# A transformer layer with 4-bit weights: q, k and v weights on ScalarE's DMA queue, a store moved ahead of a load, two GpSimd passes moved to the end of a loop

**Trace summary.** One profiled execution on the slowest core, in us unless ns is written; L12 is line 12 of the kernel. 1 busy time (PEld: TensorE's weight loads), 2 busy tenths in 40 slices (PEclk: granted clock), 3 DMA queues, 4 the chain that ended last, 5 costly groups with the idle time before them and its releaser, 6 DMA issues.

```text
span 117.2 us, 2281 instructions; the slowest of 8 cores (115.7 to 117.2 us)
## 1 busy us (share of the span) xinstructions
PE 106.7 (91%) x858; PEld 61.6 (53%) x858; DVE 92.2 (79%) x182; ACT 51.9 (44%) x93; POOL 41.8 (36%) x40
## 2 busy tenths in 40 slices
PE   5924988999998999999999799997999999999991
PEld 2302877844443444444444244364555566989980
DVE  5329999999999999999999999999799742203041
ACT  5417666322543332233434324679469853231310
POOL 7753713450535555444329438162000000402200
PEclk9999599999999999999999999999999999999999
DMA  2789938735689155897526920000000000000022
GB/s 74 160 211 296 256 65 206 247 73 127 160 92 349 52 134 115 146 217 211 105 62 127 303 59 0 0 6 2 6 0 6 0 0 0 6 0 0 6 88 91
DMA packets 10691, 11.88 MB, mean 101 GB/s; under 512 B 1368, under 2 KB 6936, under 8 KB 10680
## 3 DMA queue, kind: packets, MB, share of 16 engines
q1 hardware_dynamic: 10680, 11.74, 40.1%
HBM read 9.73 MB, written 1.97 MB: 100 GB/s over the span
## 4 chain that ended last, share of the span: by engine, by line
PE 57%; DVE 25%; issue 8%; DMA 5%; SPq 1%; ACT 1%; DVEq 0%
PE bank L795 24%; PE bank L986 17%; DVE bits L605 6%; DMA xs<-in_x 5%; PE bank L935 4%; DVE W L626 4%; PE bank L884 3%; PE bank L876 3%; PE bank L915 3%; DVE x_space L578 3%; DVE qk_space L635 3%; DVE W L620 2%; PE bank L956 2%; DVE mx L660 2%; PE bank L940 1%
## 5 line engine op out<-in xcount | busy, mean ns | idle before, releaser
L795 PE MATMUL bank<-xT,W 128*128 128x512 f16 x192 | 43.7, 379 | 0.0
L392 POOL TENSOR_TENSOR W<-inter,W 128x512 f16<-128x512 f32 x16 | 22.2, 1386 | 29.2 <-ACT W L468 29.2
L795 PEld LDWEIGHTS bank<-xT,W 128*128 128x128 f16 x192 | 18.7, 98 | 20.7 <-DVE inter L679 0.2
L986 PE MATMUL bank<-W 128*128 128x256 f16 x192 | 24.7, 273 | 0.0
L463 ACT ACTIVATE gel<-bank 128x512 f32<-128x512 f32 x16 | 9.5, 596 | 26.6 <-PE bank L795 26.6
L986 PEld LDWEIGHTS bank<-W 128*128 128x128 f16 x192 | 17.5, 98 | 4.2 <-issue 1.9
L660 DVE TENSOR_REDUCE mx<-bank 128x2 f32<-128x512 f32 (+1 forms) x24 | 15.4, 682 | 0.0
L486 ACT ACTIVATE qk_space<-bank 128x512 f32<-128x512 f32 x24 | 13.1, 595 | 4.5 <-DVE bank L687 4.5
L468 ACT ACTIVATE W<-inter 128x512 f16<-128x512 f32 x16 | 10.0, 625 | 7.0 <-DVE inter L679 6.9
L605 DVE TENSOR_SCALAR bits<-code 128x512 int32<-128x512 int32 x24 | 12.8, 573 | 0.0
L687 DVE TENSOR_TENSOR bank<-bank,mask_sb 128x256 f32<-128x256 f32 (+1 forms) x24 | 11.1, 515 | 1.8 <-PE bank L915 1.7
(11 more groups left out here) (73 smaller groups left out, 105.1 us busy)
## 6 DMA issues: line engine op xcount, KB each, us to landing
code<-in_codes SPq DMA_DIRECT2D x12, 256.0 KB, 6.8
scale<-ws_scales SPq DMA_DIRECT2D x10, 256.0 KB, 6.5
stack<-qk_space SPq DMA_DIRECT2D x4, 256.0 KB, 5.6
w_space<-in_qkv_wT SPq DMA_DIRECT2D x3, 256.0 KB, 6.4
ks<-stack SPq DMA_DIRECT2D x12, 64.0 KB, 2.5
qs<-stack SPq DMA_DIRECT2D x12, 64.0 KB, 2.4
xs<-in_x SPq DMA_DIRECT2D x2, 256.0 KB, 4.5
out<-res SPq DMA_DIRECT2D x4, 128.0 KB, 1.7
```

The source lines that it names most:

```text
L392: nc.gpsimd.tensor_tensor(inter16(n, 1), inter32(n), inter16(n, 0), ALU.subtract).then_inc(inter_low, 1)
L795: last = mm(dst, lhs(a, pl), rhs(a, pr), start=start and n == 0, stop=stop and n == len(terms) - 1, skip_group_check=True)
L986: last = mm(out_sums(s4, tail), inter16(n, pl)[:, s4 // 2, (s4 % 2) * P:(s4 % 2 + 1) * P], W[:, par, pr, cols], start=n == 0 and s4 % 2 == ...
```

**Starting point.**

| what | value |
|---|---|
| time, median of 2 runs (from, to) | 120.55 us (119.25 to 121.86) |
| profiled execution: its own time / its span | 119.36 us / 117.2 us |
| spans of the 8 cores | 115.7 to 117.2 us |
| busy: TensorE, VectorE, ScalarE, GpSimd | 91%, 79%, 44%, 36% |
| transfers on the one hardware queue | 11.74 MB, 40.1% of 16 engines |

**Reference program.**

```python
xn = layernorm(x)                                   # x: 16 x 256 x 256, f32
qkv = xn @ qkv_w.T + qkv_b                          # 16 heads of 16
q, k = q * emb, k * emb                             # emb: table of sin and cos
attn = softmax(where(causal, q @ k.T / 4, -inf))
a = (attn @ v) @ out_w.T + out_b
Wg, Wu, Wd = LUT[nibbles] * scales                  # 2048 hidden, a scale for each 32 weights
f = (gelu_tanh(xn @ Wg.T) * (xn @ Wu.T)) @ Wd.T
return x + a + f
```

**Change tried.** On SyncE's queue the loads of the weights of q, k, v and of the table are gone; ScalarE issues them on its own queue ahead of its first work. The store of the high part of sequence 0's q and k goes ahead of the codes of slice 3, and the scales of slice 3 go between the two stack loads. On GpSimd the low part of the output weights and the sum of x and the output bias move from tiles 13 and 11 of the loop to behind it. On VectorE the statistics of the second half of x go behind the first half's normalisation and the low part of q's weights.

```diff
@@ SyncE
             load_x(1)
-            for third in range(2):
-                cols = slice(third * C, (third + 1) * C)
-                sp.dma_start(wqkv_in[:, :, cols], qkv_wT[:, :, cols]).then_inc(wqk_loaded[third], 16)
             load_codes(0)
             sp.dma_start(qb[:, :], qkv_b).then_inc(qb_in, 16)
-            sp.dma_start(emb_sb[:, :], emb).then_inc(emb_in, 16)
-            sp.dma_start(wqkv_in[:, :, 2 * C:3 * C], qkv_wT[:, :, 2 * C:3 * C]).then_inc(wv_loaded, 16)
             load_codes(1)
...
             load_scales(2)
-            load_codes(3)
-            load_scales(3)
             sp.wait_ge(qk_high, 1)
             store_stack(0, 0)
+            load_codes(3)
             sp.wait_ge(qk_low[0], 2)
             store_stack(0, 1)
             load_stack(0, 0)
+            load_scales(3)
             load_stack(0, 1)
@@ GpSimd
                 if n >= 1:
                     low_of_inter(n - 1)
-                if n == 13:
-
-                    pool.wait_ge(wo_high, 1)
-                    nc.gpsimd.tensor_tensor(wo[:, :, 1, :], wo_in[:, :, :], wo[:, :, 0, :], ALU.subtract).then_inc(wo_low, 1)
-                if n == 11:
-
-                    pool.wait_ge(ob_in, 16)
-                    for tt in range(SUB):
-                        pool.wait_ge(x_low[tt], 1)
-                    nc.gpsimd.tensor_tensor(xs[:, :, :], xs[:, :, :], ob[:, :].unsqueeze(1).broadcast_to([P, SUB, C]),
-                                            ALU.add).then_inc(xres_ready, 1)
             low_of_inter(NTILES - 1)
+            pool.wait_ge(wo_high, 1)
+            nc.gpsimd.tensor_tensor(wo[:, :, 1, :], wo_in[:, :, :], wo[:, :, 0, :], ALU.subtract).then_inc(wo_low, 1)
+            pool.wait_ge(ob_in, 16)
+            for tt in range(SUB):
+                pool.wait_ge(x_low[tt], 1)
+            nc.gpsimd.tensor_tensor(xs[:, :, :], xs[:, :, :], ob[:, :].unsqueeze(1).broadcast_to([P, SUB, C]),
+                                    ALU.add).then_inc(xres_ready, 1)
             low_of_att(0)
@@ ScalarE
+            def load_w(third, loaded):
+                cols = slice(third * C, (third + 1) * C)
+                act.dma_start(wqkv_in[:, :, cols], qkv_wT[:, :, cols]).then_inc(loaded, 16)
+
+            load_w(0, wqk_loaded[0])
+            load_w(1, wqk_loaded[1])
+            load_w(2, wv_loaded)
+            act.dma_start(emb_sb[:, :], emb).then_inc(emb_in, 16)
             act.wait_ge(warm_filled, 1)
@@ VectorE
             stats_of_x(0)
             moments_of_x(0)
-            stats_of_x(1)
             high_of_x(0)
             all_of_x(0)
             high_of_x(1)
+            all_of_x(1)
             low_of_x(0)
-            all_of_x(1)
+            low_of_wqkv(0, wqk_high, 1, wqk_low)
+            stats_of_x(1)
             moments_of_x(1)
-            low_of_wqkv(0, wqk_high, 1, wqk_low)
             low_of_wqkv(1, wqk_high, 2, wqk_low)
             for tt in range(2, SUB):
                 high_of_x(tt)
+            for tt in range(2, SUB):
                 all_of_x(tt)
             code_bits(0)
```

**Estimate beforehand.** It took VectorE's chain to bound the head, stack landing the store, and GpSimd's pass the code shifts; -1.6 - 0.3 - 1.0 + 0.5 = -2.4 us gave 117.0 (profiled) or 118.2 (median), forecast 117.6 us, range 115.7 to 119.9.

**After the run.** New time over old: 1.045, so slower.

The changed kernel takes 125.15 us (median of 11 runs, 124.06 to 126.14) against 119.55 us for the kernel before (median of 10 runs): 1.045 times as long, interval 1.041 to 1.049, which is 5.4 us. In some executions half of the chip runs at a lower clock, and such runs are left out of the ratio. Its profiled execution took 124.70 us, with a span of 122.7 us on the slowest core.

The account below looks back on a forecast made before the run.

Parts of the forecast that it names:

- the one on the store: Store of q and k's stack: with slice 3 behind it, the scores' operands come sooner, an estimated 0.3 us gained.
- The head: Start of the kernel: VectorE normalises x's first half earlier and q's weights come sooner, so TensorE projects sooner; 1.6 us gained.
- TensorE hardly waited: At the scores: TensorE hardly waited for their operands, the reason given for a store gain of only 0.3 us.
- The delay of x's first half: Head: the weights on a second queue share the transfer engines with x, delaying its first half an estimated 0.6 us.
- Both waits must shorten: Head: VectorE's 3.14 us for x's second half and ScalarE's 2.65 us for q's weights must shorten for earlier projection.
- The GpSimd passes: Passes moved behind the loop: TensorE's 0.97 us idle goes, 1.0 us gained; later code shifts held, 0.5 us back.
- the 0.5: After about 80 us: code shifts held up to 2.36 us, partly filled by down products; an estimated 0.5 us lost.
- The way to a slower end: Weights delay x's first half by 2.2 us and held shifts stall attention 2.36 us: near 121.6 us; slower, chance 0.08.

**Why the prediction was wrong.**

It forecast 117.6 us (115.7 to 119.9), faster by 2.4 us from the profiled execution; the kernel became slower by 5.4 us. The step that failed is the one on the store: it expected the operands of the scores sooner, and the reordered loads brought them later. The head, expected 1.6 us faster, was slower as well.

**Main cause.** The load of 256 KB of scales was put on SyncE's queue between the eight and the four loads that bring q and k back from DRAM. On the slowest core the last of the four was issued at 29.87 us, 0.89 us later than before, and the four landed 5.8 to 6.5 us after issue, where all twelve took 2.2 to 3.0. So the first scores started at 36.43 us instead of 32.38, and TensorE idled 3.69 us. With that move alone the kernel before went from 119.18 to 124.47 us, and on its slowest core the eight loads ahead of the scales landed in 2.3 to 2.7 us, the four behind them in 5.8 to 7.8. With that move alone taken out, the changed kernel took 119.63 us.

The Trainium skill's page "DMA: Bandwidth & Descriptors", in its section "Queues, rings and completion order", says that each transfer engine consumes a queue's descriptors in the order of its ring. The trace of the slowest core agrees: the scales, issued at 27.71 us, took 6.6 us, and the loads behind them landed with them or later. On the fastest core, which lost nothing, the first of the four landed at 30.0 us, ahead of the scales at 30.5. The slowest core's transfer engines were also nearly full: their busy share was 0.90 to 1.07 from 33 to 37 us. Whether the order on the queue or the full engines held the four loads back was not separated, as no run put the scales on another queue; nor is it shown why only some cores lost.

**The clock made it worse.** Through that wait TensorE's granted clock fell. One-microsecond windows of the slowest core of the changed kernel (columns: us, busy time and instructions of PE, PEld, DVE, ACT and POOL, clock, DMA share, GB/s):

```profile
33.00:34.00 1.00, 0.00 (x0) 0.00 (x0) 1.00 (x1) 0.38 (x1) 0.78 (x1) 1.00 0.90 218
34.00:35.00 1.00, 0.00 (x0) 0.00 (x0) 1.00 (x3) 0.04 (x1) 0.00 (x0) 1.00 1.05 196
35.00:36.00 1.00, 0.00 (x0) 0.00 (x0) 1.00 (x2) 0.59 (x1) 0.34 (x1) 0.53 1.03 267
36.00:37.00 1.00, 0.57 (x9) 0.37 (x10) 0.12 (x1) 0.00 (x0) 1.00 (x1) 0.50 1.07 229
```

Without work from 33 us on, the clock goes from 1.00 to 0.50, from 2.4 to 1.2 GHz, and the 12 matmuls after the first scores take 4.77 us. Another core of the same execution waited less and kept its clock:

```profile
34.41 0.40 PE L876 MATMUL bank<-ks,qs 48*128 48x128 f16 x8 [1.27 <-DMA ks<-stack]
...
35.19 2.75 PE L795 MATMUL bank<-xT,W 128*128 128x512 f16 x12
```

It ended at 118.1 us, and the time is that of the slowest core. With 12 matmuls on zeros, whose result nobody uses, put into the wait, the ratio to the kernel before fell from 1.045 to 1.025.

Point by point:

- *The store, "worth an estimated 0.3 us".* The prediction looked at how long the store of q and k takes, and reasoned that with slice 3 out of its way the scores' operands come sooner. This step failed, and it decided the sign. For the codes of slice 3 the direction holds: with its scales in their old place and the codes behind the store, TensorE waited for the stack on no core, and with the codes ahead of it on three (0.52 to 0.84 us). The times, 1.0046 and 1.011 of the kernel before, have intervals that touch, so the size is not shown. But the scales had not gone behind the operands; they had gone in front of four of the twelve loads, and the scores wait for all twelve. "TensorE hardly waited" (0.4 us for the weight load there on the slowest core) was read as little to gain, when it also means no slack to lose.
- *The head, "1.6 us" of gain.* The weights on a second queue and VectorE's new order were to let TensorE project sooner; the sign was wrong. The delay of x's first half, put at 0.6 us, was about 0.1 (its statistics started at 3.93 us in the mean of the eight cores before, 4.04 after), and it was normalised from 6.43 us on. But "Both waits must shorten", and the one on ScalarE did not: its work on the raw scales of the packed weights, which stands ahead of q's weights, began at 7.26 us instead of 4.58, so it came to the weights at 8.84 us against 8.89. The first projection also waits for the low part of x. GpSimd makes it behind its copies of the identity matrix, which came at 8.87 us, and behind the split of the raw scales, and it ended at 11.59 us. So the first projection started at 12.69 us against 12.38. The second half of x, which that projection does not need, is normalised ahead of the first product with the table in VectorE's list; its statistics began at 10.98 us against 8.18, and the product at 16.44 against 16.03.
- *What the head cost.* The head alone measured 1.014 of the kernel before (120.73 us against 119.18), and the second queue without VectorE's new order 1.021. With the head alone the first product with the table is 0.66 us later in the mean of the eight cores (15.30 before, 15.96), and the second scores are 1.19 us later (35.79 and 36.98); behind them nothing differs. Of the 0.53 us between, 0.34 lies on two of the cores, which at a clock of 0.50 needed 4.46 and 4.27 us for 24 projection matmuls that take 2.79 on the others; most of the rest lies on a core that waited 1.73 us for the stack.
- *The GpSimd passes, 1.0 us gained in the middle and 0.5 us given back.* Moving them behind the loop was to free VectorE's code shifts and to hold later ones. Both sizes were right: 1.04 and 0.49 us on the slowest cores. From the second scores to the first shifted scores the mean of the cores is 37.53 or 37.54 us in all four profiled kernels that keep the passes in the loop, 36.50 or 36.51 in the four that move them, whether the scores were late or not; from there to the end it is 41.02 and 41.52. The gain was read from a row, TensorE's 0.97 us of idle time; the 0.5 had no sum behind it, and that it fits is luck. The next code shifts were held for 2.44 us, as the 2.36 us pass let expect. By times the net is small: with the head changed and SyncE's old order, 1.011 with the passes moved against 1.014 without, with overlapping intervals.
- *The way to a slower end*, in which x's first half comes late and the held shifts stall the attention, named neither the late stack loads nor the clock.

The same page of the Trainium skill, in "Issuing engines are not separate DMA queues", says that transfers issued by several engines run on the same 16 transfer engines and interleave, and that issuing from more engines saves only the issuing time. The trace agrees: the loads of the weights left SyncE's list, and the raw scales, loaded on SyncE's queue and first in ScalarE's list, were usable 2.68 us later on the slowest core (4.58 to 7.26 us).

**What to carry to other kernels.**

When a load is moved, look at what now stands behind it on its queue, and ask which wait needs the last of those: a wait for twelve small loads ends when the one behind the large load lands. Loads on a second queue can delay the first queue's: here the raw scales of the packed weights became usable 2.68 us later. List the urgent transfers that will share the time with them, and what each engine does ahead of the operand you want sooner. An engine that waits longer may also come back at a lower clock, so price a new wait by the rows behind it as well as by its length: here 12 matmuls took 4.77 us instead of 2.75.

**What the runs showed of the hardware.**

The same program lost very different amounts on cores of one execution: with only the load of slice 3's scales moved, the first scores started between 31.98 and 36.35 us, and the spans ran from 116.4 to 122.9 us. Idle for 1.27 us, a core's TensorE kept its clock; idle for 3.69 us, another's came back at 1.2 GHz and needed 4.77 us for 12 matmuls that take 2.75, so that 12 matmuls on zeros put into the wait paid for themselves. In the head, with only the weights' queue and VectorE's order changed, the same 24 matmuls took 2.79 us on six cores of one execution and 4.46 and 4.27 on the other two.
